# The first layer's leaky step split in a two-layer graph attention kernel, with the linear part's sums made by the transform's product

### What is the reference?

```python
def _gatv2(x, src, dst, Wl, bl, Wr, br, att, bias):
    xl = (x @ Wl + bl).reshape(N, H, C)
    xr = (x @ Wr + br).reshape(N, H, C)
    e = jax.nn.leaky_relu(xl[src] + xr[dst], NEG_SLOPE)      # slope 0.2
    logits = jnp.einsum('ehc,hc->eh', e, att)
    m = jax.ops.segment_max(logits, dst, num_segments=N)
    p = jnp.exp(logits - m[dst])
    s = jax.ops.segment_sum(p, dst, num_segments=N)
    out = jax.ops.segment_sum(xl[src] * (p / s[dst])[..., None], dst, num_segments=N)
    return out.reshape(N, H * C) + bias
...
n = _layernorm(x)
h = elu(_gatv2(n, ..., layer 0)); h = _gatv2(h, ..., layer 1)
x = x + h
x = x + ffn(_layernorm(x))
```

### Which lines change?

Layer 0 takes the split form too, and the branches go. The four sums aren't made per tile on GpSimd and VectorE, as layer 1's are: `Wl0` gets four more columns, Wl0 times 0.2 `att` summed by head, which are centred with the rest, so one product gives the 512 columns and the four sums. A bank holds 512 float32 columns, so the 516 go as two halves of 258 into two banks, two products for each one before; two pairs of banks stand in place of three banks. `whi`, `wlo`, the row tiles and the table of layer 0 have 516 columns; both `att` vectors are loaded first.

```diff
-        row = sb("t0_row", [P, DR, 2, D])
+        row = sb("t0_row", [P, DR, 2, DX])                     # DX = D + H = 516, HALF = 258
+    psL = [g["all_banks"][:, i:i + 2, 0:HALF] for i in (0, 2)]
...
+            dve.wait_ge(s["att_loaded"], 32)
+            att = g["att"][0]
+            link(dve.scalar_tensor_tensor(row[:, 0:KC, 1, 0:D], wl[:, :, 0:D], SLOPE,
+                                          att[:, :].unsqueeze(1).to_broadcast([P, KC, D]), ALU.mult, ALU.mult))
+            link(dve.tensor_reduce(wl[:, :, D:DX], row[:, 0:KC, 1, 0:D].rearrange("p k (h c) -> p k h c", h=H), AX.X, ALU.add))
+            dve.sem_inc(s["w_att"], 1)
+            link(dve.tensor_scalar(att[:, :], att[:, :], 1.0 - SLOPE, None, ALU.mult))
...
-                dve.scalar_tensor_tensor(row[0:r, u, 1, :], psL[t % 3][0:r, :], m[:, 1:2], g["shift"][0][0:r, :],
+                dve.scalar_tensor_tensor(row[0:r, u, 1, :].rearrange("p (a d) -> p a d", a=2), psL[t % 2][0:r, :, :], m[:, 1:2],
+                                         g["shift"][0][0:r, :].rearrange("p (a d) -> p a d", a=2),
                                          ALU.mult, ALU.add).then_inc(s["left"], 1)
...
             def multiply(t):
-                r, ps = size(t), psL[t % 3]
                 pe.wait_ge(s["low"], t + 1)
-                need(pe, s["left"], t - 2)
-                multiply_split(pe, ps[0:r, :], hi[:, t % 3, :, 0:r], lo[:, t % 2, :, 0:r], whi, wlo).then_inc(s["multiplied"], 1)
+                need(pe, s["left"], t - 1)
+                multiply_wide(pe, psL[t % 2][0:size(t), :, :], hi[:, t % 3, :, 0:size(t)], lo[:, t % 2, :, 0:size(t)], whi,
+                              wlo).then_inc(s["multiplied"], 1)
...
-            def product_own(t):
-                if split:
-                    return
-                b = t % ZR
-                pool.wait_ge(s["leaky"], t + 1)
-                pool.tensor_tensor(z[:, b, 0, :], z[:, b, 0, :], att[:, :], ALU.mult).then_inc(s["product_own"], 1)
...
-                dve.scalar_tensor_tensor(z[:, b, :, :], z[:, b, :, :], SLOPE, z[:, b, :, :], ALU.mult, ALU.max).then_inc(s["leaky"], 1)
-
-            def product(t):
-                if split:
-                    return
-                b = t % ZR
-                dve.wait_ge(s["leaky"], t + 1)
-                dve.tensor_tensor(z[:, b, 1, :], z[:, b, 1, :], att[:, :], ALU.mult).then_inc(s["product"], 1)
+                dve.scalar_tensor_tensor(z[:, b, :, :], z[:, b, :, :], 0.0, att[:, :].unsqueeze(1).to_broadcast([P, 2, D]),
+                                         ALU.max, ALU.mult).then_inc(s["leaky"], 1)
...
+def multiply_wide(pe, ps, hi, lo, whi, wlo):
+
+    for cc in range(KC):
+        for x, v, first, final in ((hi, whi, cc == 0, False), (hi, wlo, False, False), (lo, whi, False, cc == KC - 1)):
+            for a in range(2):
+                last = pe.matmul(ps[:, a, :], x[:, cc, :], v[:, cc, a * HALF:(a + 1) * HALF], start=first, stop=final)
+    return last
```

More of the change, by code:

```diff
@@ L25 @@
 MERGE = 0.03
+DX = D + H
+HALF = DX // 2
 BIG = 1e30
@@ L40 @@
 MR = 8
-AR = (6, 5)
-SPLIT = (False, True)
+AR = 5
 WR = 6
@@ L116, in sb @@
         return ctx.enter_context(nc.sbuf_tensor(name, shape, dt))
-    rows = [nc.dram_tensor(f"rows{l}", [N, 2, D + H * l], F32, kind="Internal") for l in range(2)]
+    rows = [nc.dram_tensor(f"rows{l}", [N, 2, DX], F32, kind="Internal") for l in range(2)]
     touched = [nc.dram_tensor(f"touched{l}", [P * T, D], F32, kind="Internal") for l in range(2)]
@@ L131, in build @@
         g["eps"] = sb("eps", [P, 1])
-        g["whi"], g["wlo"] = sb("whi", [P, KC, D], F32R), sb("wlo", [P, KC, D], F32R)
+        g["whi"], g["wlo"] = sb("whi", [P, KC, DX], F32R), sb("wlo", [P, KC, DX], F32R)
         g["node_slot"] = sb("node_slot", [P, n_tiles], I32)
@@ L138, in build @@
             g[k] = ctx.enter_context(nc.semaphore(k))
-        g["banks"] = [ctx.enter_context(nc.psum_tensor(f"bank{i}", [P, D], F32)) for i in range(8)]
+        g["all_banks"] = ctx.enter_context(nc.psum_tensor("bank", [P, 8, D], F32))
+        g["banks"] = [g["all_banks"][:, i, :] for i in range(8)]
         gnn = ExitStack()
@@ L146, in build @@
         g["att"] = [sb(f"v_att{l}", [P, D]) for l in range(2)]
-        g["shift"] = [sb(f"v_shift{l}", [P, D]) for l in range(2)]
+        g["shift"] = [sb(f"v_shift{l}", [P, DX]) for l in range(2)]
         g["bias_ones"] = sb("bias_ones", [33, P], F32R)
@@ L191, in transform_first @@
     A = n_tiles
-    psL, psH = banks[0:3], [banks[3][:, 0:A], banks[3][:, 256:256 + A]]
-    psV, psJ = ([m[:, c0:c1] for m in banks[4:6]] for c0, c1 in ((0, A), (256, 256 + A)))
-    psD, psO = [m[:, 0:P // 2] for m in banks[6:8]], banks[3]
+    psL = [g["all_banks"][:, i:i + 2, 0:HALF] for i in (0, 2)]
+    psM, psMA, psO = banks[0], banks[1], banks[6]
+    psH = [psO[:, 0:A], psO[:, 256:256 + A]]
+    psV, psJ = ([m[:, c0:c1] for m in banks[6:8]] for c0, c1 in ((0, A), (256, 256 + A)))
+    psD = [m[:, 0:P // 2] for m in banks[4:6]]
     HIST, RANK = 2, 48
@@ L214, in sb @@
             return c.enter_context(nc.sbuf_tensor(name, shape, dt))
-        wl = sb("wl", [P, KC, D])
+        wl = sb("wl", [P, KC, DX])
         mean_of = sb("mean_of", [P, P])
@@ L244, in transform_first @@
         tail = sb("tail", [P, P])
-        s = group(nc, c, "t0", "wl_loaded w_mean w_centred w_high w_low wr_loaded vectors_loaded att_loaded edges_loaded "
-                  "zeroed masks edge_digits paired chain stats aggregated scale inverted offset normed high low "
+        s = group(nc, c, "t0", "wl_loaded w_att w_mean w_centred w_high w_low wr_loaded vectors_loaded att_loaded edges_loaded "
+                  "zeroed masks paired chain stats aggregated scale inverted offset normed high low "
                   "multiplied left one_hots hist hist_copied sums base base_ready slots digit_T digit_copied looked_up counted "
@@ L254, in _ @@
         def _(sp):
-            sp.dma_start(wl[:, :, :], weight_view(w["Wl0"])).then_inc(s["wl_loaded"], 16)
+            sp.dma_start(wl[:, :, 0:D], weight_view(w["Wl0"])).then_inc(s["wl_loaded"], 16)
             def load(t):
@@ L322, in _ @@
         def _(act):
+            for l in range(2):
+                act.dma_start(g["att"][l][:, :], bcast(w[f"att{l}"])).then_inc(s["att_loaded"], 16)
             act.wait_ge(s["zeroed"], 7)
@@ L330, in _ @@
                               g["src"][e_full * P:E].rearrange("(p t) -> p t", t=1)).then_inc(s["edges_loaded"], 16)
-            act.dma_start(g["shift"][0][:, :], bcast(w["bl0"])).then_inc(s["vectors_loaded"], 16)
+            act.dma_start(g["shift"][0][:, 0:D], bcast(w["bl0"])).then_inc(s["vectors_loaded"], 16)
             act.dma_start(add_bias[:, :], bcast(w["bias0"])).then_inc(s["vectors_loaded"], 16)
@@ L335, in _ @@
             act.dma_start(g["wr"][:, :, :], weight_view(w["Wr0"])).then_inc(s["wr_loaded"], 16)
-            for l in range(2):
-                act.dma_start(g["att"][l][:, :], bcast(w[f"att{l}"])).then_inc(s["att_loaded"], 16)
             def root(t):
@@ L347, in norm @@
                 need(act, s["stored"][u], 16 * (t // DR))
-                act.activation(row[0:r, u, 0, :], xin[0:r, t % XR, :], ACT.Identity, scale=m[:, 1:2],
+                act.activation(row[0:r, u, 0, 0:D], xin[0:r, t % XR, :], ACT.Identity, scale=m[:, 1:2],
                                bias=m[:, 0:1]).then_inc(s["normed"], 1)
@@ L366, in _ @@
             act.wait_ge(s["wr_loaded"], 16)
-            act.wait_ge(s["att_loaded"], 32)
         @block.vector
@@ L386, in _ @@
                                    ALU.mult, ALU.add)
+            dve.memset(row[:, :, 0, D:DX], 0.0)
+            dve.memset(g["shift"][0][:, D:DX], 0.0)
             dve.wait_ge(s["wl_loaded"], 16)
+            dve.wait_ge(s["att_loaded"], 32)
[5 more added lines that the diff above has]
+            link(dve.tensor_scalar(att[:, :], att[:, :], 1.0 - SLOPE, None, ALU.mult))
             dve.wait_ge(s["w_mean"], 1)
-            link(dve.tensor_tensor(wl[:, :, :], wl[:, :, :], psL[0][:, :].unsqueeze(1).to_broadcast([P, KC, D]), ALU.subtract))
+            dve.tensor_tensor(wl[:, :, 0:D], wl[:, :, 0:D], psM[:, :].unsqueeze(1).to_broadcast([P, KC, D]), ALU.subtract)
+            dve.wait_ge(s["w_mean"], 2)
+            link(dve.tensor_tensor(wl[:, :, D:DX], wl[:, :, D:DX], psMA[:, 0:H].unsqueeze(1).to_broadcast([P, KC, H]), ALU.subtract))
             dve.sem_inc(s["w_centred"], 1)
@@ L395, in _ @@
             dve.wait_ge(s["vectors_loaded"], 32)
-            link(dve.tensor_tensor(g["shift"][0][:, :], g["shift"][0][:, :], add_bias[:, :], ALU.add))
+            link(dve.tensor_tensor(g["shift"][0][:, 0:D], g["shift"][0][:, 0:D], add_bias[:, :], ALU.add))
             dve.wait_ge(s["edges_loaded"], 16 * (4 if e_rest else 2))
@@ L520, in _ @@
             for cc in range(KC):
-                last = pe.matmul(psL[0][:, :], mean_of[:, :], wl[:, cc, :], start=(cc == 0), stop=(cc == KC - 1))
```

(69 more changed lines are left out.)

### What does the profiler show before the change?

One profiled execution on the slowest core, in us unless ns is written; L12 is line 12 of the kernel. 1 busy time (PEld: TensorE's weight loads), 2 busy tenths in 40 slices (PEclk: granted clock), 3 DMA queues, 4 the chain that ended last, 5 costly groups with the idle time before them and its releaser, 6 DMA issues. The chain is left out here.

```text
span 2857.1 us, 40086 instructions
## 1 busy us (share of the span) xinstructions
PE 2634.0 (92%) x11263; PEld 1798.3 (63%) x11263; DVE 2517.3 (88%) x5323; ACT 1573.3 (55%) x3715; POOL 1328.3 (46%) x1204
## 2 busy tenths in 40 slices
PE   6999999798998679999996999976999999999996
PEld 4777777443433268888884444433888888766664
DVE  6989998599999967777996899997999999589997
ACT  3544555235555445555551366664888888545554
POOL 0012220388887257777775466633333333124443
PEclk8999999899999889999998999997999999999998
DMA  8989999668889568877776599978999999789998
GB/s 323 341 310 319 320 320 337 254 192 244 251 245 251 170 223 282 274 270 267 261 264 226 179 295 293 292 226 281 368 355 355 345 345 344 248 200 248 252 249 151
DMA packets 318999, 783.43 MB, mean 274 GB/s; under 512 B 53585, under 2 KB 54129, under 8 KB 308571
## 3 DMA queue, kind: packets, MB, share of 16 engines
q1 hardware_dynamic: 220152, 540.32, 53.8%
q0 software_dynamic: 96176, 236.78, 32.7%
q10 hardware_dynamic: 2452, 3.79, 0.4%
HBM read 468.57 MB, written 329.39 MB: 279 GB/s over the span
## 5 line engine op out<-in xcount | busy, mean ns | idle before, releaser
L1006 PE MATMUL bank<-wr,nT_e 128*128 128x512 f32 x1264 | 583.8, 605 | 36.9 <-DVE z_e L827 29.5
L1200 PE MATMUL bank<-whi,t_hi 128*128 128x512 f32 x1256 | 521.7, 415 | 23.0 <-DVE t_lo L422 23.0
L1202 PE MATMUL bank<-whi,t_lo 128*128 128x512 f32 x1256 | 498.4, 397 | 0.0
L1201 PE MATMUL bank<-wlo,t_hi 128*128 128x512 f32 x1256 | 497.8, 396 | 0.0
L1006 PEld LDWEIGHTS bank<-wr,nT_e 128*128 128x128 f32 x1264 | 231.9, 194 | 281.3 <-issue 260.9
L1045 POOL DMA_INDIRECT turned<-touched,node_slot x157 | 174.0, 1108 | 313.1 <-DMA turned<-in_x 290.4
L720 POOL DMA_INDIRECT ring_e<-rows,dst_row x158 | 204.4, 1293 | 178.0 <-POOLq L88 103.7
L1200 PEld LDWEIGHTS bank<-whi,t_hi 128*128 128x128 f32 x1256 | 237.7, 189 | 73.0 <-issue 16.4
L1202 PEld LDWEIGHTS bank<-whi,t_lo 128*128 128x128 f32 x1256 | 237.0, 189 | 56.5
L1201 PEld LDWEIGHTS bank<-wlo,t_hi 128*128 128x128 f32 x1256 | 238.3, 190 | 45.6
L1395 PE MATMUL bank<-g_hi,whi 128*128 128x512 f32 (+1 forms) x640 | 264.3, 413 | 0.0
(11 more groups left out here) (264 smaller groups left out, 6082.0 us busy)
## 6 DMA issues: line engine op xcount, KB each, us to landing
rows<-t_row SPq DMA_DIRECT2D x156, 516.0 KB, 3.4
rows<-t_row SPq DMA_DIRECT2D x156, 512.0 KB, 4.3
touched<-acc_e SPq DMA_DIRECT2D x158, 256.0 KB, 4.4
xin<-in_x SPq DMA_DIRECT2D x156, 256.0 KB, 4.6
xTin<-in_xT SPq DMA_DIRECT2D x156, 256.0 KB, 3.4
vin<-rows SPq DMA_DIRECT2D x156, 256.0 KB, 4.0
turned<-rows SPq DMA_DIRECT2D x156, 256.0 KB, 5.0
turned<-in_x SPq DMA_DIRECT2D x156, 256.0 KB, 5.8
```

Of the source, the lines that this page charges most:

```text
L1006: pe.matmul(psR[b][:, :], nT[:, b, cc, :], wr[:, cc, :], start=(cc == 0), stop=False)
L1200: pe.matmul(ps, hi[:, cc, :], whi[:, cc, :], start=(cc == 0), stop=False)
L1201: pe.matmul(ps, hi[:, cc, :], wlo[:, cc, :], start=False, stop=False)
L1202: last = pe.matmul(ps, lo[:, cc, :], whi[:, cc, :], start=False, stop=(cc == KC - 1))
```

### What were the times without the change?

| | |
|---|---|
| time, median of 3 runs | 2863.79 us (2862.62 to 2865.38) |
| profiled execution | 2858.78 us, span 2857.1 us |
| busy over the span | TensorE 2634.0 us (92%), VectorE 2517.3 us (88%), ScalarE 1573.3 us (55%), GpSimd 1328.3 us (46%) |
| first transform, 100 to 150 us | of 50 us: TensorE 50.00 busy, VectorE 48.89, clock 1.00, DMA share 0.97 |
| first edge pass, 700 to 750 us | TensorE 44.48, VectorE 49.52, GpSimd 41.04, clock 0.97, DMA share 0.87 |
| second edge pass, 1700 to 1750 us | TensorE 50.00, VectorE 49.44, GpSimd 33.61, clock 1.00, DMA share 0.97 |

### Faster or slower?

The kernel now needs 1.4% less time.

The change takes 2822.02 us (median of 4, 2821.35 to 2824.18) against 2863.29 us, a ratio of 0.9857 (95% interval 0.9844 to 0.9871): 41 us less. The forecast was 2849 us, range 2818 to 2876. The time lies in the range, but the gain is 2.8 times the one forecast.

The account below looks back on a forecast made before the run. It took TensorE to set the first transform's pace up to 450 us and to hold the changed first edge pass; -52 for the pass, +34 for the transform and +3 give -15 us, 2849 us, range 2818 to 2876.

Parts of the forecast that it names:

- the second pass's time for the first: First edge pass: with the second pass's instructions it takes that pass's 354.1 us instead of 405.9 us, -52 us.
- a product removed on VectorE and one on GpSimd: First edge pass, held by VectorE at 5.20 us a tile: the change removes both products; neither got its own size.
- TensorE would hold the pass: First edge pass after the change: held by TensorE like the second pass, which takes 4.54 us a tile.
- the price of a product of half the columns: First transform: 258 columns take 0.107 + 0.02 = 0.127 us, a tile 3.06 us against 2.80, +0.26 us.
- The case that the forecast gave for time in proportion to the columns: First transform: a 258-column product takes 0.117 us, the transform costs nothing, time near 2815 us; no chance of its own.
- the first 130 tiles pay: First transform up to 450 us: TensorE sets the pace, 3.28 us a tile, so 130 x 0.26 = +34 us.
- the last 27 hide the price: First transform after 450 us: the pace exceeds a tile's products, so the last 27 tiles should add nothing.
- a pace of 3.1 us: First transform after 450 us: 3.1 us a tile with DMA at 0.92, more than a tile's products need.
- +3 us for work on the weights and wider rows: Weight work mostly beside the mean's product, and rows 0.8% larger: +3 us in all.

### Why was the prediction wrong in its size?

**The main cause of the outcome: the first edge pass lost two products per tile, 51.8 us of its 403.5.** The forecast took the second pass's time for the first, -52 us, and that was right: 351.7 us after, against 351.9 us for the second pass. With only the pass changed it took 352.4 us, and the whole span fell by 56.3 us.

**Why the pass got shorter was told too simply.** The forecast named a product removed on VectorE and one on GpSimd, and priced neither. Put back alone, VectorE's lengthens the pass by 36.3 us, GpSimd's by 21.4 us. GpSimd has room for its 1.28 us; but a VectorE instruction that meets it waits until it ends: 13 of 57 VectorE products in 600 to 900 us lasted 1.77 to 1.89 us instead of 0.68. The Trainium skill, page "SBUF — State Buffer", section "SBUF: two separate sides", says that a VectorE instruction with two inputs in SBUF and a GpSimd instruction that reads SBUF take one pair of ports in turn, each for a whole instruction. The traces agree: VectorE's product, the weighted sum and once the leaky step (2.49 instead of 1.22 us), all with two SBUF inputs, are the ones that wait. The pair sums, with one input in PSUM, and the reductions, with a single input, stay within 1.20 to 1.23 us, though 53 and 60 of their 79 run beside GpSimd's product in the kernel before. With neither product TensorE is 99% busy in the middle of the pass and no longer waits for VectorE, and the gain ends at 4.5 us a tile; that TensorE would hold the pass the forecast had right.

**The step that failed is the price of a product of half the columns.** The forecast was 0.02 us fixed plus the columns at 2.4 GHz, 0.127 us, +0.26 us a tile and +34 us over 130 tiles, with +3 us for the start and wider rows. The 258-column product took 0.1197 us and a tile's products +0.085 us, and the whole transform ended 18.0 us later instead of 37. That is 19 of the 26 us between the forecast's gain of 15 us and the 41 us measured. What the 512-column product takes over 512/2.4 GHz is nearly all in proportion to the columns: 0.1182 us at 256 and 0.2323 us at 512 give 0.446 ns a column and 4 ns fixed. The price's mistake was to put the whole gap of a single measured width into a constant. The case that the forecast gave for time in proportion to the columns, 0.117 us and 2815 us, was the nearer one by the product; its transform at no cost was not, and its 2815 us lie 7 us under the time. At the lower clock there is no such gap: in the first tiles, at 0.50, products of 512 start 0.43 us apart and pairs of 258 too, and 512 columns at 1.2 GHz would be 0.427 us. For an isolated product the Trainium skill, page "TensorE: Matmul & The Clock Gate", section "Back-to-back issue gap", gives columns/2.4 + 2.5 ns, or 0.216 us at 512, and about 0.131 us for a stream of weight loads and products. This trace, a stream with weight loads, has 0.232 us, with other work on every engine, so it bears out neither figure. Why a column takes 0.446 ns here and not 0.417 isn't settled.

**It was also wrong about which tiles pay.** The forecast let the first 130 tiles pay, since TensorE would set their pace, and the last 27 hide the price behind a pace of 3.1 us set by DMA. The runs showed nearly the reverse. In the first 40 tiles both kernels take 3.08 us a tile, more than the 2.87 us of the halved products, with VectorE 48.89 us busy of 50 in both, and they pay 0.2 us together. The last 27 pay 3.1 us. The pace of 3.1 us came from one window, 450 to 500 us, in which TensorE waits 3.2 us for VectorE's last work on the sort and then runs 3.4 us at the half clock, from 487 to 490 us; the tiles round these stretches follow one another every 2.79 us. Two breaks in the sort of the edges, which runs between the tiles, cost about 4 and 1 us and were in no term of the sum: there TensorE waits 1.0 us longer each time, for a pair of banks to come free, where the kernel before had three banks and waits for something else. In the kernel that only halves the 512 columns and adds none the first 40 tiles pay nothing either.

**The start was right in size and for another reason.** The forecast gave +3 us for work on the weights and wider rows. The first tile came 3.1 us later because the two att vectors were loaded beside Wl0, which landed at 9.7 instead of 6.6 us. With one asked for behind Wl0 and the other later, the first tile came at 35.0 instead of 37.6 us, against 34.6 us in the kernel before.

**The sum again with what was measured:** -51.8 for the pass, +18.0 for the transform with its start, together -33.8 us, where the forecast had -15. Of the 41.3 us between the medians 37.5 are in the two traces. The traces show 3.7 us beyond the sum: 0.6 us since the pass starts only 17.4 us later, 2.5 us between the last pair sum of the first pass and the first of the second, and the rest behind it. All that is code which the change leaves alone, and isn't explained.

### What carries over to other kernels?

Where one layer of a kernel already has the new form, the time of its stage, first to last start of one instruction per tile, is the best forecast for the other. For a product of another width take two widths in the same trace before a fixed cost is read out of one; a width at the floor, here 32 columns, tells nothing of the slope. Then see tile by tile where that engine sets the pace: here 40 of 157 tiles had room for the longer products. Before work is moved to an idle GpSimd, look at the longest VectorE instructions with two SBUF inputs, not at the medians.

### What did the runs show of the hardware that wasn't expected?

- With a product of 4 columns behind each of 512 the granted clock stayed at 0.50 from 18 to 1335 us but for two stretches of 3.4 us, with TensorE busy nearly all the time: 3585.5 us instead of 2822. With 388 and 128 columns the kernel took 2911.31 us, at a clock of 1.00 from 100 to 150 us. What keeps the clock down isn't shown.
- Halving a float32r product from 512 to two of 256 columns, each with its own weight load of 0.19 us, cost 4 ns per product pair: 2 x 118.2 against 232.3 ns. The loads hide behind products of 0.118 us; products of 32 columns with a load each still start 0.111 us apart in the kernel before.
- Two halves of 258 columns don't take the same: 118.1 and 121.6 ns in turn at the transform's end, 256 and 256 both take 118.2 ns. The runs don't tell whether the two more columns or the place where the second half starts does it.
- A GpSimd product that VectorE waited for only once, for 1.2 us, put back alone, made the edge pass 21.4 us longer (373.1 against 351.7 us), about 16 us of it by VectorE instructions of up to 1.9 instead of 0.74 us.
